# A fused eight-layer kernel: attention, filters, convolution and triangle re-tiled in one change

## The diff under test

- Filter products: the contraction's 35 used rows are packed into 64 partitions and loaded twice, once in each half of the array. The two products of a turn's part use one half each, and their results go to banks 4 and 5.
- Turn order: the first filter product of a turn moves between the projections of K and Q, the filters start one turn earlier, K uses one bank, and VectorE weighs the Q of the unit before ahead of the new Q.
- The context is formed per head, 16 products of 32 x 32 blocks in place of 4 of 128 x 128, and one VectorE instruction scales it in place of four.
- The attention's output is formed once for four units, its eight matmuls in turn over the four column quarters.
- The norms of the attention's output start inside the last turns.
- The convolution's last quarter is copied once, regrouped by 16 TensorE products and added by one instruction, in place of 16 additions.
- The triangle's `xm`, `gate` and `upd` are kept column by column, and the read of `xm` by the b projection is contiguous.

```diff
-FILT_FROM = 5
+FILT_FROM = 4
+BUSY_DRAIN = 1
...
+BUSY_STU = 1
+
+
+FILTER_ROWS = [(at + to, rows) for at in (0, 64)
+               for to, rows in ((0, slice(0, KF)), (KF, slice(64, 64 + AR)), (KF + AR, slice(KF + AR, 64)))]
+QN = 6
...
-            return (4 if i // CH == LN_TRI else 6) + i % 2
+            return (4 if i // CH in (1, LN_TRI) else 6) + i % 2
...
-        cwt = cut(3 * 64).rearrange("p (k g c) -> p k g c", k=3, c=C)
+        qn = buf(BANK, QN)
+        cwt = cut(2 * NQ * 64).rearrange("p (k g c) -> p k g c", k=2 * NQ, c=C)
...
-            load("w_stu_in", w_stu[:, :], d["w_stu"])
-            half = FRACS // 2
-            for n in range(2):
-                load("w_spec_in", wm_raw[:, half * n:half * n + half, :].rearrange("p f m -> p (f m)"),
-                     d["w_spec"][:, half * n * C * C:half * (n + 1) * C * C])
+            for to, rows in FILTER_ROWS:
+                load("w_stu_in", w_stu[to:to + rows.stop - rows.start, :], d["w_stu"][rows, :])
+            for to, rows in FILTER_ROWS:
+                load("w_spec_in", wm_raw[to:to + rows.stop - rows.start, :, :].rearrange("p f m -> p (f m)"), d["w_spec"][rows, :])
...
-                if u >= 3:
-                    pool.wait_ge(S("attn_ps"), u - 2)
-                link(pool.tensor_tensor(qn[:, u % 3, :], qe[:, u % 2, :], qw[:, u % 2, :], ALU.mult))
+                link(pool.tensor_tensor(qn[:, u % QN, :], qe[:, u % 2, :], qn[:, u % QN, :], ALU.mult))
...
             pool.wait_ge(S("sig4"), 1)
-            link(pool.tensor_scalar(phi_cols[0:32, :], phi_cols[0:32, :], sig4[0:32, :], None, ALU.mult))
-            link(pool.tensor_scalar(phi_cols[32:64, 0:T:2], phi_cols[32:64, 0:T:2], sig4[32:64, :], None, ALU.mult))
-            link(pool.tensor_scalar(phi_cols[32:64, 1:T:2], phi_cols[32:64, 1:T:2], nsig4[32:64, :], None, ALU.mult))
+            link(pool.tensor_scalar(phi_cols[:, 0:T:2], phi_cols[:, 0:T:2], sig4[:, :], None, ALU.mult))
+            link(pool.tensor_scalar(phi_cols[:, 1:T:2], phi_cols[:, 1:T:2], odd_sig4[:, :], None, ALU.mult))
             pool.sem_inc(S("phi_cols"), 1)
...
@@ -529,9 +530,10 @@
                     pe.wait_ge(S("wm_seg"), 1)
                 else:
                     pe.wait_ge(S("filt_sb"), m)
-                for e in (2 * m, 2 * m + 1):
-                    last = full(bank[:, 1, (e % 2) * T:(e % 2 + 1) * T],
-                                wm_raw.rearrange("p f (d e) -> p (f d) e", e=C)[:, :, e], phi_cols)
+                for half in range(2):
+                    rows = slice(64 * half, 64 * half + 64)
+                    last = full(bank[:, 4 + half, 0:T],
+                                wm_raw.rearrange("p f (d e) -> p (f d) e", e=C)[rows, :, C // 2 * half + m], phi_cols[rows, :])
                 last.then_inc(S("filt_ps"), 1)
...
                 if u == 0:
                     pe.wait_ge(S("ln_applied"), CH)
                     pe.wait_ge(S("wvo"), 1)
-                if u >= 2:
-                    pe.wait_ge(S("k_exp"), u - 1)
-                full(bank[:, 5 * (u % 2), :], wk[:, q, :], flat(xn, j)).then_inc(S("k_ps"), 1)
+                if u >= 1:
+                    pe.wait_ge(S("k_exp"), u)
+                full(bank[:, 0, :], wk[:, q, :], flat(xn, j)).then_inc(S("k_ps"), 1)
+                for m in filter_turn(u, 0):
+                    filters(m)
                 if u >= 1:
                     pe.wait_ge(S("q_shift"), u)
                 full(bank[:, 2, :], wq[:, q, :], flat(xn, j)).then_inc(S("q_ps"), 1)
                 if u >= 1:
                     pe.wait_ge(S("v_sb"), u)
                 for i in range(4):
-                    last = full(bank[:, 4, i * P:(i + 1) * P], xn[:, j * BANK + i * P:j * BANK + (i + 1) * P],
+                    last = full(bank[:, 1, i * P:(i + 1) * P], xn[:, j * BANK + i * P:j * BANK + (i + 1) * P],
                                 wvo[:, q, :])
                 last.then_inc(S("v_ps"), 1)
...
                 for g in range(2):
-                    for h in range(2):
-                        i = 2 * g + h
-                        last = mm(bank[:, 6, g * P:(g + 1) * P], kN[:, u % 2, i * P:(i + 1) * P],
-                                  vo[:, u % 2, i * P:(i + 1) * P], start=(h == 0), stop=(h == 1))
+                    for half in range(2):
+                        for h in range(HEADS):
+                            cols = slice((2 * g + half) * P + C * h, (2 * g + half) * P + C * h + C)
+                            last = mm(bank[C * h:C * h + C, 6, g * C:(g + 1) * C], kN[:, u % 2, cols], vo[:, u % 2, cols],
+                                      start=(half == 0), stop=(half == 1))
                 last.then_inc(S("ctx_ps"), 1)
...
-            def attn_out(u):
-                j, q = divmod(u, NQ)
-                pe.wait_ge(S("ctx_sb"), u + 1)
-                pe.wait_ge(S("q_norm"), u + 1)
+            def attn_out(j):
+                pe.wait_ge(S("ctx_sb"), NQ * (j + 1))
+                pe.wait_ge(S("q_norm"), NQ * (j + 1))
                 if j >= 1:
                     pe.wait_ge(S("attn_y"), j)
                 for g in range(2):
-                    last = full(bank[C * q:C * q + C, 7, g * T:(g + 1) * T], cwt[:, u % 3, g, :],
-                                qn[:, u % 3, g * T:(g + 1) * T])
+                    for q in range(NQ):
+                        u = NQ * j + q
+                        last = full(bank[C * q:C * q + C, 7, g * T:(g + 1) * T], cwt[:, u % (2 * NQ), g, :],
+                                    qn[:, u % QN, g * T:(g + 1) * T])
                 last.then_inc(S("attn_ps"), 1)
+
+            def centre_y(j):
+                pe.wait_ge(S("attn_y"), j + 1)
+                ln_centre(pe, CH + j, flat(yb, j))
 
             for i in range(U + 3):
                 if i < U:
                     attn_proj(i)
                 if 0 <= i - 1 < U:
                     attn_mid(i - 1)
-                for m in filter_turn(i, 0):
-                    filters(m)
                 if 0 <= i - 2 < U:
                     attn_ctx(i - 2)
-                if 0 <= i - 3 < U:
-                    attn_out(i - 3)
+                if U - 4 < i <= U:
+                    pe.wait_ge(S("filt_sb"), C // 2)
+                    keep_busy(BUSY_DRAIN, 4)
+                if i >= 3 and (i - 3) % NQ == NQ - 1:
+                    attn_out((i - 3) // NQ)
                 for m in filter_turn(i, 1):
                     filters(m)
-            def attention_done(j):
-                pe.wait_ge(S("filt_sb"), C // 2)
-                pe.wait_ge(S("attn_y"), [1, 2, CH, CH][j])
-
-            ln_pe(pe, 1, ln_src[1], attention_done)
-
-
-            keep_busy(BUSY[2], 4)
+                if i == U:
+                    centre_y(0)
+                if i == U + 1:
+                    pe.wait_ge(S("filt_sb"), C // 2)
+                    centre_y(1)
+                    ln_spread(pe, CH)
+            centre_y(2)
+            ln_spread(pe, CH + 1)
+            centre_y(3)
+            ln_spread(pe, CH + 2)
+            ln_spread(pe, CH + 3)
+
+
+            keep_busy(BUSY[2], 7)
...
-            keep_busy(BUSY[3], 6)
+            keep_busy(BUSY_STU, 6)
+            pe.wait_ge(S("stu_rows"), 1)
+            for r in range(NQ):
+                for q in range(NQ):
+                    last = full(bank[C * q:C * q + C, 3, r * P:(r + 1) * P], ident[:, C * r:C * r + C],
+                                both.rearrange("p (n b) -> p n b", b=B)[:, :, G * q:G * q + G])
+            last.then_inc(S("stu_cols"), 1)
+            keep_busy(BUSY_STU, 6)
             pe.wait_ge(S("x_stu"), CH)
             ln_centre(pe, CH * LN_TRI + CH - 1, tokens(xQ, CH - 1))
...
             for k in range(2):
                 for m in range(16):
                     cols = (xnH[:, m, :, :].rearrange("p g w -> p (g w)") if k == 0
-                            else xmQ.rearrange("p g (h w) -> p (g h) w", w=W)[:, :, m])
+                            else xm[:, m * P:(m + 1) * P])
...
-            act.wait_ge(S("w_stu_in"), 16)
-            link(act.activation(sig4[0:64, :], sigma[0:64, :], ACT.Ln))
-            link(act.activation(sig4[0:64, :], sig4[0:64, :], ACT.Exp, scale=0.25))
-            act.activation(nsig4[32:64, :], sig4[32:64, :], ACT.Copy, scale=-1.0).then_inc(S("sig4"), 1)
+            act.wait_ge(S("w_stu_in"), 16 * len(FILTER_ROWS))
+            link(act.activation(sig4[:, :], sigma, ACT.Ln))
+            link(act.activation(sig4[:, :], sig4[:, :], ACT.Exp, scale=0.25))
+            for at, sign in ((0, 1.0), (32, -1.0), (64, 1.0), (96, -1.0)):
+                last = act.activation(odd_sig4[at:at + 32, :], sig4[at:at + 32, :], ACT.Copy, scale=sign)
+            last.then_inc(S("sig4"), 1)
             act.wait_ge(S("wvo_ps"), 1)
             act.wait_ge(S("wvo_zero"), 1)
...
             def a_y(j):
-                act.wait_ge(S("attn_ps"), NQ * (j + 1))
+                act.wait_ge(S("attn_ps"), j + 1)
```

(95 more changed lines are left out.)

## The computation

```python
# 1: linear attention, per image
q, k, v = jnp.split(qkv, 3, axis=-1)                     # 4 heads of 32
q = jax.nn.softmax(q, axis=-1) * (1.0 / np.sqrt(DIM_HEAD))
k = jax.nn.softmax(k, axis=1)
v = v * (1.0 / n)
context = jnp.einsum('bnhd,bnhe->bhde', k, v)
out = jnp.einsum('bhde,bnhd->bnhe', context, q)
out = jnp.einsum('bhwd,dc->bhwc', out, w_out) + b_out    # then a layer norm over c
# 2: spectral filters: causal convolutions over 256, 128, 64 and 32 tokens
out = jnp.einsum('btkd,k,kde->bte', U_plus, s, Mpp)
out = out + jnp.einsum('btkd,k,kde->bte', U_minus, s, Mpm)
...
# 3: triangle
a = jax.nn.sigmoid((x @ Wa1 + ba1) * (x @ Wa2 + ba2))
b = jax.nn.sigmoid((x @ Wb1 + bb1) * (x @ Wb2 + bb2))
g = jax.nn.sigmoid(x @ Wg + bg)
z = jnp.einsum('bikc,bkjc->bijc', a, b)
return g * (_ln(z, ln2_g, ln2_b) @ Wz + bz)
```

## Baseline

| what | before |
|---|---|
| time, median of 3 runs | 501.35 us (499.7 to 503.72) |
| time of the profiled execution | 500.5 us |
| span in its profile | 498.7 us |
| granted TensorE clock, mean | 0.974 |
| busy: PE, PEld, DVE, ACT, POOL | 460.4, 290.6, 264.7, 180.4, 32.6 us |
| one filter's copy by ScalarE, L939, mean | 1056 ns |
| one addition of the convolution's result, L1165, mean (16 for a quarter) | 382 ns |
| last context products (119.79) to the end of the attention's norm (137.24), by the chain | 17.4 us |
| chain that ended last: PE, DVE, ACT, issue | 67%, 19%, 8%, 4% |

### One profiled run, no edit

How to read it: one execution, slowest core, us unless ns; L and a number is a source line. 1 busy time by engine, 2 the same in 40 slices (tenths; PEclk the granted TensorE clock), 3 DMA queues, 4 the chain that set the end, 5 groups by cost and what they waited for, 6 DMA issues and landing times.

```text
span 498.7 us, 6421 instructions
## 1 busy us (share of the span) xinstructions
PE 460.4 (92%) x2488; PEld 290.6 (58%) x2488; DVE 264.7 (53%) x566; ACT 180.4 (36%) x362; POOL 32.6 (7%) x32
## 2 busy tenths in 40 slices
PE   6999999998879999998998998998999899999991
PEld 2456677765327476753764855485475575475490
DVE  3599878787579140105105645646533736633745
ACT  1785766663650000001002272454504510504360
POOL 0135221123000000000000000000000000000000
PEclk8999999998999999999999999998999988999996
DMA  9300000059940000000002000000000000000003
GB/s 276 152 2 1 1 0 1 1 128 224 197 85 0 2 0 0 1 0 0 1 2 41 1 1 1 1 1 2 0 1 2 1 0 1 0 2 1 0 1 85
DMA packets 6506, 15.20 MB, mean 30 GB/s; under 512 B 2619, under 2 KB 5323, under 8 KB 5707
## 3 DMA queue, kind: packets, MB, share of 16 engines
q1 hardware_dynamic: 5899, 14.25, 11.7%
q10 hardware_dynamic: 576, 0.52, 0.3%
HBM read 5.86 MB, written 1.05 MB: 14 GB/s over the span
## 4 chain that ended last, share of the span: by engine, by line
PE 67%; DVE 19%; ACT 8%; issue 4%; DMA 1%; POOLq 0%; SPq 0%; DVEq 0%; ACTq 0%
PE bank L510 22%; PE bank L622 19%; PE bank L791 5%; PE bank L203 5%; PE bank L736 3%; PE bank L747 3%; PE bank L197 3%; DVE xQ L1165 2%; ACT lnv L262 2%; PE bank L219 2%; PE bank L578 1%; ACT rs L267 1%; DVE attn_scratch L1129 1%; ACT sq L256 1%; DVE xn L249 1%
## 5 line engine op out<-in xcount | busy, mean ns | idle before, releaser
L622 PE MATMUL bank<-xn,arena 128*128 128x512 f32 (+15 forms) x332 | 88.9, 427 | 2.4 <-DVE xn L249 2.4
L622 PEld LDWEIGHTS bank<-xn,arena 128*128 128x128 f32 x332 | 56.3, 190 | 36.0 <-issue 27.0
L256 ACT ACTIVATE sq<-bank 128x512 f32<-128x512 f32 x36 | 21.3, 591 | 119.5 <-PE bank L197 98.6
L510 PE MATMUL bank<-sb_consts 128*128 128x512 f32 (+1 forms) x140 | 62.5, 571 | 0.0
L1165 DVE TENSOR_TENSOR xQ<-bank,xQ 32x128 f32<-32x128 f32 x64 | 24.5, 382 | 33.1 <-PE bank L656 18.0
L203 PE MATMUL bank<-sq,sb_consts 128*128 128x512 f32 x72 | 38.4, 615 | 0.9
L510 PEld LDWEIGHTS bank<-sb_consts 128*128 128x128 f32 x140 | 25.3, 194 | 23.3 <-issue 23.1
L262 ACT ACTIVATE lnv<-bank 128x512 f32<-128x512 f32 x36 | 21.5, 598 | 33.6 <-PE bank L203 33.6
L510 PE MATMUL bank<-xn,sb_w_attn 128*128 128x512 f32 x64 | 31.1, 604 | 0.6 <-DVE attn_scratch L1106 0.5
L1174 DVE TENSOR_TENSOR arena<-bank,rs 128x512 f32<-128x512 f32 x4 | 2.8, 692 | 51.7 <-ACT rs L267 51.7
L791 PEld LDWEIGHTS bank<-arena,sb_w_late 128*128 128x128 f32 x180 | 23.0, 191 | 11.1 <-DVE arena L1332 8.0
(11 more groups left out here) (191 smaller groups left out, 690.2 us busy)
## 6 DMA issues: line engine op xcount, KB each, us to landing
arena<-arena SPq DMA_DIRECT2D x4, 1024.0 KB, 16.5
arena<-in_w_spec SPq DMA_DIRECT2D x2, 1024.0 KB, 9.5
arena<-arena SPq DMA_DIRECT2D x4, 512.0 KB, 8.2
sb_w_late<-in_w_late SPq DMA_DIRECT2D x1, 1100.5 KB, 12.6
xR<-in_x SPq DMA_DIRECT2D x4, 256.0 KB, 4.4
arena<-arena SPq DMA_DIRECT2D x4, 256.0 KB, 4.1
sb_w_attn<-in_w_attn SPq DMA_DIRECT2D x1, 641.0 KB, 6.7
arena<-arena SPq DMA_DIRECT2D x4, 128.0 KB, 2.5
```

The source lines that it names most:

```text
L256: act.activation(sq[:, i % 2, :], bank[:, i % CH, :], ACT.Square).then_inc(S("ln_squared"), 1)
L510: return mm(ps, lhsT, rhs, start=True, stop=True)
L622: return mm(bank[:, k, lo * B:hi * B], lhs, cols[:, at * B:(at + hi - lo) * B], start=start, stop=stop, **kw)
```

## Expected

TensorE was taken to pace the eight turns with filters, VectorE the other eight. Gains of 7, 5, 5 (drain), 3 (last quarter) and 3.3 us (b projection), less half a us, some 23 us, gave 478.5 us, range 470 to 488.

## Measured

The kernel now needs 3.3% less time.

| | before | after |
|---|---|---|
| time, median of 4 runs each | 500.52 us (498.37 to 503.72) | 484.56 us (483.06 to 485.62) |
| ratio to before | | 0.9674, 95% interval 0.9612 to 0.9735 |
| profiled execution: time, span | 500.5, 498.7 us | 483.95, 482.1 us |
| granted TensorE clock, mean | 0.974 | 0.979 |
| busy: PE, PEld, DVE, ACT, POOL | 460.4, 290.6, 264.7, 180.4, 32.6 us | 436.9, 265.7, 251.4, 179.1, 31.6 us |

The account below looks back on a forecast made before the run.

Parts of the forecast that it names:

- A steady turn without filters: Attention turns paced by VectorE: one scaling replaces four of 0.22 us, so a turn falls from 5.48 to 4.85 us.
- A steady turn with filters: Attention turns paced by TensorE: from 7.10 to 6.2 us, with TensorE needing about 5.6 us and ScalarE 5.3 us.
- The overlap of the two half-array products: In turns with filters, two half-array filter products overlap and free some 0.9 us a turn, if rows overlap as columns do.
- the turns' sum: Attention turns: 7 us saved in eight turns with filters and 5 us in eight without.
- all extra work at the start: Start of the kernel: extra loads and ScalarE instructions may cost half a us.
- The drain: From the last context products to the normed output, 17.4 us: loses about 5 us, since three of four norms start early.
- Last quarter and triangle: Convolution's last quarter: 6.2 us of additions become about 3 us. Triangle's b projection, read contiguously: 7.1 to 3.8 us.
- The filters' transfers: Between attention and convolution: the filters end earlier, so their transfers still land before the convolution wants them.
- The way to a slower kernel: Filter turns: products wait for ScalarE's copy, Q behind them; 2.5 us a turn, 20 us in eight, 506 us; slower at 0.02.

## Review

### Why the prediction was right in its direction and 6 us short

**The main cause.** The kernel went from 500.5 to 484.6 us because four stages of one chain each became a few us shorter: the drain of the attention (a turn begins with VectorE's maximum over K, and the drain runs from the last of these to the normed output) 4.5 us, its turns 4.3, the convolution's last quarter 3.4 and the triangle 2.9, 15.2 of the 16.6 us between the two profiled spans. Two parts were isolated by undoing them alone: with each filter product over all 128 rows the changed kernel took 487.1 us, with the norms behind the last turn 487.4. The last quarter and the triangle, which explain 6.3 us, are read from the two traces and were not undone. The prediction had 478.5 us, from gains of 12 us in the turns, 5 in the drain, 3 in the last quarter and 3.3 in the triangle, less half a us at the start.

**A steady turn without filters: right, and better.** Forecast: one VectorE scaling in place of four takes such a turn from 5.48 to 4.85 us. Measured: 4.66. From the scaling's start to the next K maximum it was 0.96 us with four instructions and 0.14 with one, which is the whole 0.82 us.

**A steady turn with filters: right in size, partly by luck.** Forecast: from 7.10 to 6.2 us. Measured: 6.0 in seven of eight. Two terms were off, in opposite directions. The overlap of the two half-array products was put at 0.9 us a turn; with each product over all 128 rows (which doubles the filters and leaves the number of columns as it is) the same turns took 6.4 us, so it is 0.4 us, and 2.6 us of the time. And the context products, 0.98 us a turn before and 0.39 now, had no term at all.

**The step that failed: the turns' sum took every turn for a steady one and had no term for what starts them.** 7 us and 5 us were forecast for eight turns of each kind, and 4.3 came in all: 4.25 in the eight with filters, 0.1 in the seven others. Three things were missing.

The first filter turn took 8.81 us, not 6.0: its first product stands between K and Q and waited 2.77 us for GpSimd's last sum of the filter weights, which comes only behind the third normalised Q; and in the window from 44 to 48 us TensorE was granted 0.63 of full speed. Started one turn later, and nothing else changed, the filters no longer waited for GpSimd, that window was granted 1.00, and the kernel took 481.0 us. That is over half of the 6 us that were missing.

The turn from the second K maximum to the third took 8.08 us in the profiled execution, where it was 5.06 before: ScalarE waited 2.1 us for the filters' inputs, which now come in six pieces. From 8 to 16 us 210 GB/s were moved, and 426 with whole loads; the pieces then went on at 146 GB/s until 28 us. The prediction put all extra work at the start at half a us. Whether a typical execution pays for the pieces is open: the profiled executions of all six edited kernels began their turns 1.8 to 3.5 us later, with a granted clock of 0.57 to 0.79 from 8 to 16 us, and this turn took 4.95 to 5.20 us in them, with slow pieces and with whole loads alike; and with whole loads put back alone the kernel took 485.4 us, no less.

The rest, some 2 us, is that the steady gain was multiplied by eight. The traces have 15 steps between K maxima, not 16. The first took about 3 us in both kernels; in the kernel before, the first step with filters took 5.48 us and not 7.10; and in the kernel after the last step took 5.80 us, with 1.06 us of waiting behind the outputs of four units, in place of 5.48.

**The drain: right in size, for the wrong reason.** Forecast: 5 us, since three of four norms start early. Measured: 4.5 from the last K maximum, but with the norms put back behind the last turn the drain took 19.9 us in place of 18.5, so they explain 1.4. Another part is the clock: the kernel before fell to 0.63 from 120 to 124 us, where its outputs took 1.72 us and its last context products 1.97, against 0.99 and 0.98 at full speed, so 1.7 us as an estimate from these rows, and the kernel after ran its drain at full speed. About 1.4 us are left for fewer and shorter products, the output of four units formed at once among them. Neither of the last two was isolated.

**Last quarter and triangle: right.** Forecast 3 and 3.3 us, measured 3.4 and 2.9. The filters' transfers also landed in time, as forecast: they had ended by 136 us, and the convolution began at 139.49. The last quarter's 6.3 us of additions became 2.6 us of copy, products and one addition. In the triangle the b projection gave its 3.4 us (7.1 to 3.7) and 0.4 us went back behind the output products (from the first of them to the norm's last variance product 10.1 us before, 10.5 after), where each addition into a strided x takes 1080 ns in place of 692.

**The way to a slower kernel: it came in part.** The prediction's way to 506 us held that Q would wait behind each filter product for ScalarE's copy, 2.5 us a turn. Q did wait behind a filter product for 2.77 us, once, and for GpSimd. For ScalarE's copy the product between K and Q waited 0.41 to 0.61 us in five of the later turns, and 1.59 us in the second turn with filters when they started a turn later. So the mechanism was there, in most turns at a quarter of the feared size or less.

### What to carry to other kernels

When a stage is inserted ahead of the work that paces a loop, add up its readiness for the first iteration by itself: the steady turn says nothing about the turn in which its inputs are still being made. Here one constant, for a start one turn later, gave 3.6 us. Multiply a steady gain only by the number of turns that are steady: here four of the 15 steps between K maxima were not. An idle stretch on TensorE may be paid twice, as the wait and as a slower clock behind it: look at the granted clock of the window after each wait (it fell in all five profiles that had the wait of 2.8 us, and in one of two that had one of 1.59 us). And undo one part alone before crediting it: the early norms had seemed to give the drain's 4.5 us and gave 1.4.

### What the runs showed of the hardware

- Two products of 64 rows by 256 columns in different halves of the array took 0.74 us from the start of the pair to the next product, in the same half 1.18, and two over all 128 rows 1.09. In different halves both start within 0.01 us. Two products in one half were no cheaper than two over the whole array.
- A context as four products of 128 x 128 took 0.98 us of TensorE, as 16 products of 32 x 32 blocks over the four column quarters 0.39.
- While 128 rows were loaded in pieces of 16, 3 and 45 rows, 210 GB/s were moved from 8 to 16 us with a DMA share of 1.08, and 146 GB/s from 16 to 28 us with 0.94; with whole loads it was 426 GB/s from 8 to 16 us with 1.03. The busy share alone hid the difference. Which property of the pieces is slow was not isolated (rows, and also bytes a row, differ).
- The kernel before, unchanged, took 498.91 us in an execution with a mean granted clock of 0.983 and 503.83 us in one with 0.968. Stretches at 1.2 GHz came behind idle ones (0.54 us busy of 4, then 0.65), but also in the experts, at 408 us, where TensorE had been busy for 4.00 us of 4 just before and where the kernel after, with the same instructions, kept full speed.
